# Queries from rows that are not normalised, scaled behind the product

## The chip, the cores and the metric

The kernel runs on all 8 cores of one Trainium2 chip, as one program with different data on each core. A core has five engines with their own instruction queues: TensorE (PE; its weight loads are listed as PEld), VectorE (DVE), ScalarE (ACT), GpSimd (POOL) and SyncE (SP, which here only issues DMAs). They meet through semaphores. An engine runs its own queue strictly in the order in which it was written, so an instruction that waits holds up all behind it. The metric is the device time of the slowest core in microseconds. The kernel before takes 110.25 us (median of 3 runs, 110.06 to 110.29).

## The reference, cut to what matters

Four sequences of 512 rows of 128 features (float32) go through two layers; each layer is a cross-attention to 32 context rows (16 heads of 8 features) and a mixture of experts. The first layer is the one that the change touches most:

```
n = layernorm(x)                       # (x - mean) / sqrt(var + 1e-5), no scale, no shift
q = n @ Wq.T + bq                      # heads of 8 features
k, v = ctx @ Wk.T + bk, ctx @ Wv.T + bv
x = x + tanh(g0) * (softmax(q k^T / sqrt(8), masked) v) @ Wo.T + bo
x = x + tanh(g1) * experts(layernorm(x))    # 8 experts, each takes the 256 rows that like it best of all 2048
x = x + tanh(g2) * attention(layernorm(x), ctx)
x = x + tanh(g3) * (2 shared + the best 4 of 16 experts)(layernorm(x))
```

In the first mixture each expert chooses among all 2048 rows. So every core must do the first attention and the router for all four sequences; from there on it keeps its own 256 rows.

## The kernel before, in words

A sequence of 512 rows is a batch b (0 to 3, the core's own one first), and has four tiles of 128 rows. Work is cut into stages that are named by two letters and two numbers. Each engine has a list of stages written out by hand (the table `ORDER`, lines 83 to 114), and the program issues them in that order. A stage of one name appears in the list of each engine that has a part in it. Eight PSUM banks are shared out by `bank_uses`: it numbers the uses of each bank in TensorE's order, and every stage waits until the use before its own has been read.

The stages that the steps of the prediction need, layer one, batch b:

- LS:0:b statistics of the raw rows (VectorE, lines 1071 and 1074), RS:0:b the inverse deviation `rstd` (ScalarE, 481 and 482).
- LA:0:b (VectorE, 1095): four products (x - mean) * rstd into `XN`. LN:0:b (TensorE, 703): four transposes of XN into bank TP; ScalarE copies them to `XT` (490). Q:0:b (TensorE, 670): `wq0` times XT into bank PQ; ScalarE adds the bias twice, into `QR` (508) and `QT` (511).
- K:0:0 (TensorE, 655) the keys of all batches; VectorE makes `kcol` (1340), and spreads it to block matrices, KR:0:b (361) and KH:0:0 (1344).
- M0:0:b the mask as rows of numbers (VectorE, 1152). V:0:0 the values (TensorE 691, VectorE 1140 and 1144), which use `ctx4`, C4:0:0 (VectorE, 1330).
- SM:t:b scores of tile t to find each row's largest (TensorE 724 and 725; VectorE takes the maximum, 1103); NM:0:b negates the maxima (1117, 1118), NT:0:b turns them (TensorE 734, ScalarE 524); ST:0:b the scores again, transposed, less the maximum (TensorE 746 and 751, ScalarE's exponentials 538).
- PV:0:b attends (TensorE 785 and 791; ScalarE's inverse sums 548 and 554), WG:0:b weighs (VectorE 1133), O:0:b projects and adds the raw rows (TensorE 805 and 808). O needs the raw transposed rows `XBT` with a bias on them, which GpSimd makes in place (XB:0:b, line 428).
- LS:1:b, RS:1:b, R0:0:b (VectorE, 1163 and 1167), RM, RE, RP: the router of layer one. PR:u:0 spreads probabilities of the own rows (TensorE 843), CM:u:0 compares with them (VectorE 1196), RK ranks (TensorE 853). PX and TT:0:b turn the probabilities (TensorE 834, ScalarE's copy `TAB`, 596); CS, FL, PK count and flag (VectorE); F1 and F2 sum the flags (TensorE 871, 877).
- UP0:i and DN:i are the experts' products (TensorE 886 and 898, ScalarE's SiLU 561), BD and Z the weighing and the sum (VectorE 1267 and 1269, ScalarE 571, TensorE 917 to 925).

Layer two, on 256 rows: WR:2 and WR:3 prepare its router (678, 682), K:1 its keys, KH:1:0 their block matrix (GpSimd, line 455), WQ:1 and KW:1:0 (TensorE 650 and 662; ScalarE copies KW's result twice, 517 and 518) fold the query weights into the keys. Then LN:2, SM:4, XT, NT:1, ST:1 (761 to 767), PV:1, O:1 (825, 827), LN:3, UP1 (940), TG, SG, DN1.

ID:n:m stands for m products of zeros on TensorE (line 911), with no use. There are three of them: ten and six at the start, two ahead of LN:3:0.

SP issues the loads in a fixed order (lines 382 to 407). The small weights are one array in six parts: EARLY, QUERIES, MASKING, PROJECT, LAYER1, CHOICE. Everything that starts the kernel (identity, keys' weights, context) lies in EARLY, and `wq0` in QUERIES.

Of the kernel before, what the change touches and what calls it, by code (L numbers as in the profile page):

```python
# [63 lines left out]
NW = _at  # L64
BITS16 = ("mask_rows", "shift_rows", "ident16", "max_rows", "gate_rows", "expert", "same_expert", "band", "tie_break")
W_PARTS = [W_COLS[_n][0] for _n in ("gates", "wq0", "shift_rows", "wo0", "wk1", "tie_break")] + [NW]
# [23 lines left out]
        UP0:10:0 UP0:11:0 DN:2:0 F1:0:0 DN:6:0 DN:3:0 WR:2:0 DN:7:0 DN:5:0 F2:0:0 Z:0:0 Z:1:0 V:1:0 LN:2:0  # L90
        LN:2:1 SM:4:0 WR:3:0 XT:0:0 SM:4:1 NT:1:0 ST:1:0 NT:1:1 ST:1:1 XT:0:1 PV:1:0 PV:1:1 O:1:0 O:1:1
        ID:11:2 LN:3:0 UP1:0:0 TG:0:0 UP1:1:0 LN:3:1 UP1:2:0 SG:1:0 SG:0:0 DN1:8:0 TG:0:1 UP1:0:1 UP1:1:1
        DN1:4:0 SG:0:1 UP1:2:1 DN1:5:0 DN1:0:0 DN1:3:0 DN1:2:0 SG:1:1 DN1:6:0 DN1:1:0 DN1:8:1 DN1:7:0 DN1:3:1
        DN1:1:1 DN1:0:1 DN1:2:1 DN1:6:1 DN1:4:1 DN1:5:1 DN1:7:1""",
    "scalar": """
        RS:0:0 LN:0:0 RS:0:1 Q:0:0 LN:0:1 Q:0:1 NT:0:0 ST:0:0 RS:0:2 PV:0:0 LN:0:2 NT:0:1 RS:1:0 ST:0:1 RS:0:3
        LN:1:0 RE:0:0 Q:0:2 PV:0:1 LN:0:3 UP0:0:0 Q:0:3 UP0:1:0 PR:0:0 UP0:2:0 PR:1:0 PR:2:0 UP0:3:0 NT:0:2
        UP0:4:0 RS:1:1 ST:0:2 TT:0:0 NT:0:3 WD:0:0 PV:0:2 PR:3:0 ST:0:3 RS:1:2 RK:0:0 RE:1:2 KW:1:0 PV:0:3
        TT:0:1 UP0:5:0 UP0:6:0 RS:1:3 RT:0:0 RE:3:3 UP0:7:0 TT:0:2 UP0:8:0 UP0:9:0 TT:0:3 UP0:10:0 UP0:11:0
        BD:0:0 BD:1:0 RS:2:0 RS:2:1 LN:2:0 LN:2:1 XT:0:0 NT:1:0 NT:1:1 ST:1:0 ST:1:1 XT:0:1 PV:1:0 PV:1:1  # L100
        RS:3:0 R1:0:0 RS:3:1 LN:3:0 R1:0:1 UP1:0:0 LN:3:1 UP1:2:0 UP1:1:0 UP1:0:1 UP1:1:1 UP1:2:1""",
    "vector": """
# [1425 lines left out]
```

## Time and profile before

| | us |
|---|---|
| median of 3 runs | 110.25 |
| the profiled execution, its own time | 110.54 |
| its span on the slowest core (core 4) | 108.8 |
| spans of the 8 cores | 106.7 to 108.8 |
| mean granted clock of the 8 cores | 1.000 on cores 0 and 6, 0.984 on the six others |
| busy: TensorE, VectorE, ScalarE, GpSimd | 97.7, 78.7, 62.0, 11.6 |

The profile is of one execution; its span runs from the first to the last instruction of a core, and its own time is 1.7 us longer. Starts and durations below are in us from the span's start. A row of a timeline gives start, duration, engine, line, operation, tile written and tiles read, shapes and count, and in brackets how long the engine had idled and for whom. TensorE's records overlap, since their ends are modelled: products of one run follow each other faster than their durations say. A row of the chain of waits gives start, the time that the piece adds to the chain, and what it is. A window row gives busy time and count of each engine in a stretch, the granted clock of TensorE (1.00 is 2.4 GHz, 0.50 is 1.2 GHz), the share of the DMA engines and GB/s.

### The profile page before, as it was taken

The page shows a single profiled execution, that of the slowest core. Times are in us where ns is not written, and L with a number is a line of the kernel's source. Part 1 is how long each engine was busy: PE and PEld are TensorE (multiplying, and loading weights), DVE is VectorE, ACT ScalarE, POOL GpSimd, SP SyncE. Part 2 cuts the span into 40 slices and gives each one's busy share as a digit, 9 for nine tenths or more (in the row PEclk, how much of TensorE's full clock was granted, in tenths as well). Part 3 has the DMA queues.
Part 4 walks back from the last instruction along what each step waited for, and adds up shares of the span by engine and source line. Part 5 has one row for each costly group of instructions (what it writes and reads, how often), then busy time and mean ns, then how long its engine had stood idle before and what let it go on. Part 6 is the DMA issues. An engine that isn't in the chain of part 4 may idle for free.

```text
span 108.8 us, 1899 instructions; the slowest of 8 cores (106.7 to 108.8 us)
## 1 busy us (share of the span) xinstructions
PE 97.7 (90%) x617; PEld 63.9 (59%) x617; DVE 78.7 (72%) x286; ACT 62.0 (57%) x136; POOL 11.6 (11%) x20
## 2 busy tenths in 40 slices
PE   6997978799899999979999899999795899689991
PEld 2243633338326567543772698888692686378890
DVE  5199989999998899689878467479497701887331
ACT  4024547470899967589935996960256226583500
POOL 3010008995000000040000000000000000000000
PEclk9999999999999999999999999999999669999999
DMA  2999999998210000000000000000000000000001
GB/s 58 195 260 224 335 309 285 359 356 264 95 47 34 3 0 0 6 0 0 0 3 0 0 6 0 0 0 0 0 0 0 6 0 0 0 3 0 6 13 35
DMA packets 3473, 7.89 MB, mean 73 GB/s; under 512 B 402, under 2 KB 1330, under 8 KB 3464
## 3 DMA queue, kind: packets, MB, share of 16 engines
q1 hardware_dynamic: 3464, 7.78, 24.2%
q8 instruction: 5, 0.08, 0.3%
q14 instruction: 4, 0.03, 0.1%
HBM read 7.65 MB, written 0.13 MB: 72 GB/s over the span
## 4 chain that ended last, share of the span: by engine, by line
PE 56%; DVE 16%; ACT 4%; issue 3%; DVEq 0%
PE bank L898 10%; PE bank L886 4%; PE bank L965 4%; PE bank L940 3%; PE bank L761 3%; PE bank L805 3%; PE bank L785 3%; PE bank L808 3%; DVE XN L1095 3%; PE bank L724 3%; PE bank L791 2%; DVE stats L1071 2%; DVE acc L1269 2%; PE bank L746 2%; PE bank L725 2%
## 5 line engine op out<-in xcount | busy, mean ns | idle before, releaser
L1103 DVE TENSOR_REDUCE mx<-bank 128x16 f32<-128x512 f32 x18 | 11.9, 681 | 1.4 <-PE bank L725 1.3
L898 PE MATMUL bank<-wdn,MID 128*128 128x256 f32 (+1 forms) x48 | 11.2, 382 | 0.0
L898 PEld LDWEIGHTS bank<-wdn,MID 128*128 128x128 f32 (+1 forms) x48 | 8.9, 190 | 1.2
L469 ACT ACT_TABLE_LOAD x7 | 9.0, 1283 | 0.1
L538 ACT ACTIVATE PT<-bank 128x512 f32<-128x512 f32 x16 | 8.3, 602 | 0.9 <-PE bank L751 0.9
L1133 DVE TENSOR_TENSOR AT<-bank,AT 128x512 f32<-128x512 f32 (+1 forms) x6 | 3.3, 556 | 7.3 <-ACT AT L554 7.2
L724 PE MATMUL bank<-KR,QR 128*128 128x512 f32 x16 | 8.1, 524 | 0.0
L481 ACT ACTIVATE log_var<-mv,eps 128x4 f32<-128x4 f32 (+1 forms) x12 | 3.6, 297 | 7.7 <-DVE mv L1074 7.5
L911 PE MATMUL bank<-idle 128*128 128x512 bf16 x18 | 6.9, 542 | 1.1 <-POOL idle L415 1.1
L1196 DVE SCALAR_TENSOR_TENSOR beats<-PRW,P,W 128x256 bf16<-128x256 f32 x16 | 7.4, 526 | 0.0
L886 PE MATMUL bank<-XT,wup 128*128 128x256 f32 (+1 forms) x24 | 7.1, 390 | 0.0
L725 PE MATMUL bank<-W,shift 128*128 128x512 bf16 x18 | 7.0, 390 | 0.0
L805 PE MATMUL bank<-W,XBT 128*128 128x136 f32 x32 | 6.4, 280 | 0.4 <-ACT TAB L596 0.4
L703 PE MATMUL bank<-W,XN 128*128 128x128 f32 x22 | 4.7, 291 | 2.2 <-DVE XN L1095 2.1
L428 POOL TENSOR_SCALAR XBT<-XBT,bo_col 128x512 f32<-128x512 f32 x4 | 6.4, 1611 | 0.2 <-POOL bo_col L437 0.2
L524 ACT ACTIVATE shift<-bank 32x512 bf16<-32x512 bf16 (+1 forms) x6 | 2.8, 472 | 6.3 <-PE bank L734 6.3
L1071 DVE BATCH_NORM_STATS2 stats<-bank 128x6 f32<-128x128 f32 x20 | 5.0, 289 | 1.8 <-PE bank L808 1.7
L808 PE MATMUL bank<-W,AT 128*128 128x136 f32 x32 | 6.3, 279 | 0.0
L1224 DVE TENSOR_SCALAR_CACHE_REDUCE unread<-TAB,cuts 128x512 bf16<-128x512 f32 (+1 forms) x8 | 5.2, 673 | 1.4 <-ACT TAB L596 1.3
L703 PEld LDWEIGHTS bank<-W,XN 128*128 128x128 f32 x22 | 2.8, 140 | 5.6 <-issue 3.9
L1095 DVE TENSOR_SCALAR XN<-X,mv,rstd 128x128 f32<-128x128 f32 x18 | 5.6, 369 | 0.3 <-ACT rstd L482 0.2
L805 PEld LDWEIGHTS bank<-W,XBT 128*128 128x128 f32 x32 | 5.1, 190 | 1.0 <-issue 0.8
(181 smaller groups left out, 210.9 us busy)
## 6 DMA issues: line engine op xcount, KB each, us to landing
XBT<-in_x_t SPq DMA_DIRECT2D x4, 256.0 KB, 12.5
wdn<-in_w_down SPq DMA_DIRECT2D x2, 512.0 KB
X<-in_x SPq DMA_DIRECT2D x3, 256.0 KB, 11.7
wup<-in_w_up SPq DMA_DIRECT2D x1, 682.0 KB, 9.5
W<-in_weights SPq DMA_DIRECT2D x1, 620.5 KB, 11.7
wdn<-in_w_dn SPq DMA_DIRECT2D x1, 576.0 KB, 21.0
wup<-in_w_up SPq DMA_DIRECT2D x1, 576.0 KB, 17.3
W<-in_weights SPq DMA_DIRECT2D x1, 456.0 KB, 12.6
```

Source lines behind the costliest of these rows:

```text
L469: act.preload_act_table_set(name)
L538: act.activation(PT[:, b % 2, c, :], bank[k][:], ACT.Exp).then_inc(read_out[k], 1)
L703: ins = pe.transpose(bank[k][:, 128 * j:128 * j + 128], rows, ident)
L724: pe.matmul(bank[k][:], rows, KR[:, at, :], start=True, stop=False)
L725: fill(k)(pe.matmul(bank[k][:], masks, w16("mask_rows"), start=False, stop=True))
L805: pe.matmul(o, XBT[:, S * b + 128 * j:S * b + 128 * j + 128], w("ident", E0), start=True, stop=False)
L808: ins = pe.matmul(o, AT[:, b % 2, t], w("wo0", E0), start=False, stop=True)
L886: fill(k)(pe.matmul(bank[k][0:fn, 0:OWN], wup[:, g, f0:f0 + fn], XT1[:, 0, :], start=True, stop=True))
L898: ins = pe.matmul(bank[k][:, 2 * D * (g % 2):2 * D * (g % 2) + 2 * D], MID[0:rows_in, NF * g + f, 128 * j:128 * j + 128], wdn[0:rows_in, f ...
L1095: dve.tensor_scalar(out_rows, rows, mv[:, t, 0:1], rstd[:, t:t + 1], ALU.subtract, ALU.mult)\
L1103: dve.tensor_reduce(mx[:, at, :], bank[k][:].rearrange("p (h k) -> p h k", h=H), AX_X, ALU.max)\
L1196: dve.scalar_tensor_tensor(beats[:, e, j, :], PRW[:, e, :], P0[:, j, e:e + 1], ties[:, j, :], ALU.subtract, ALU.is_lt).then_inc(beats_done, 1)
```

## The change

The layernorm has no scale and no shift, so its product with the weights can be taken in another order. With C = I - 1/128 (all ones), q = rstd * (x C Wq.T) + bq. The changed kernel does this in layer one:

- WC:0:0, new: TensorE multiplies `centre` with `wq0`, ScalarE copies the result to `WQC`. `wq0` is moved from the part QUERIES into EARLY for that.
- Q:0:b multiplies WQC with the raw transposed rows, which now have a tile of their own, `XR`; it waits for their load and no longer for XT. GpSimd reads XR and writes XBT.
- LN:0:b transposes `rstd`, one column spread over 128 columns by the read pattern, so that the bank holds each row's inverse deviation in all partitions; ScalarE copies that to `QN`. It waits for rstd instead of for XN.
- LA:0:b is one product of VectorE instead of four: the bank of Q times QN, into QN. ScalarE adds the bias from QN, in SBUF, into QR and QT.
- KH:1:0, the block matrix of layer two's keys, is VectorE's and no longer GpSimd's.
- The raw rows of batches 0 and 1 are loaded much earlier: batch 0 behind EARLY, batch 1 behind the second batch of X. The second half of the first batch of X goes ahead of EARLY.
- All four lists of ORDER are new. WR:2 goes from the experts into the first attention, KW:1:0 from the middle to behind F2, WR:3 ahead of V:1. The idle products are 14 and 2 at the start, and 3 ahead of NT:1:0 (`ID:1:3`); the two ahead of LN:3:0 are gone.

```diff
-W_PARTS = [W_COLS[_n][0] for _n in ("gates", "wq0", "shift_rows", "wo0", "wk1", "tie_break")] + [NW]
+W_PARTS = [W_COLS[_n][0] for _n in ("gates", "mask_rows", "shift_rows", "wo0", "wk1", "tie_break")] + [NW]
...
-        ID:0:10 K:0:0 ID:1:6 LN:0:0 Q:0:0 V:0:0 SM:0:0 SM:1:0 LN:0:1 SM:2:0 SM:3:0 Q:0:1 NT:0:0 ST:0:0 WR:0:0
+        ID:0:14 K:0:0 WC:0:0 ID:11:2 LN:0:0 Q:0:0 WR:0:0 SM:0:0 SM:1:0 SM:2:0 SM:3:0 WR:1:0 LN:0:1 V:0:0
...
-        XN = sb("XN", [128, DEPTH, TB, D])
-        XT = sb("XT", [128, DEPTH, S])
+        XR, WQC = sb("XR", [128, B * S]), sb("WQC", [128, D])
+        QN = sb("QN", [128, DEPTH, S])
...
             sp.dma_start(X[:, 0:half, :], x[0][:, 0:half, :]).then_inc(x_in[0], 16)
+            sp.dma_start(X[:, half:TB, :], x[0][:, half:TB, :]).then_inc(x_rest_in, 16)
             weights_part(EARLY)
-            sp.dma_start(X[:, half:TB, :], x[0][:, half:TB, :]).then_inc(x_rest_in, 16)
+            raw_rows(0)
             weights_part(QUERIES)
             sp.dma_start(mask0[64:96, 0:S], mask_t0[0]).then_inc(mask_in[0], 16)
             sp.dma_start(X[:, TB:2 * TB, :], x[1]).then_inc(x_in[1], 16)
+            raw_rows(1)
             weights_part(MASKING)
             weights_part(PROJECT)
-            raw_rows(0)
...
+            def centred_query_weights():
+
+                pe.wait_ge(w_in[EARLY], 16)
+                pe.wait_ge(centre_done, 1)
+                may_fill(pe, TP, "WC", 0)
+                fill(TP)(pe.matmul(bank[TP][:, 0:D], centre[:], w("wq0"), start=True, stop=True))
...
-                is_read(pe, TP, "LN", 0, b)
+                pe.wait_ge(xt_in[b], 16)
+                is_read(pe, TP, "WC", 0)
                 may_fill(pe, QUERY, "Q", b)
-                fill(QUERY)(pe.matmul(bank[QUERY][:], w("wq0"), XT[:, b % DEPTH, :], start=True, stop=True))
+                fill(QUERY)(pe.matmul(bank[QUERY][:], WQC[:], XR[:, S * b:S * b + S], start=True, stop=True))
...
-                    rows = XN[:, b % DEPTH, j, :] if a == 0 else XN1[:, a - 1, j if a == 1 else b, :]
+                    if a == 0:
+                        pe.wait_ge(rstd_done[(a, b)], 1)
+                        rows = spread(rstd[:, column(a, b, j)], 1, 128)
...
             def normalise(a, b):
+                if a == 0:
+                    is_full(dve, QUERY, "Q", b)
+                    is_read(dve, TP, "LN", a, b)
+                    dve.tensor_tensor(QN[:, b % DEPTH, :], bank[QUERY][:], QN[:, b % DEPTH, :], ALU.mult)\
+                        .then_inc(read_out[QUERY], 1)
+                    return
...
+                elif name == "KH" and a == 1:
+                    is_read(dve, PQ, "K", 1)
+                    dve.tensor_tensor(KH[1][:].rearrange("p (h k) -> p h k", h=H), spread(w("headcol"), 2, SK),
+                                      spread(kcol[:, 1, 0:SK], 1, H), ALU.mult).then_inc(kh1_done, 1)
```

How the orders stand, at three places. The first is the start, on TensorE, before (idle products, keys, transposes of XN, queries, values, first scores):

```order
L911 MATMUL bank<-idle 128x512 x10
L655 MATMUL bank<-W 128x128
L911 MATMUL bank<-idle 128x512 x6
L703 MATMUL bank<-W,XN 128x128 x4
L670 MATMUL bank<-XT,W 128x512
L691 MATMUL bank<-W,ctx 128x128 x4
L724 MATMUL bank<-KR,QR 128x512
```

The same place on TensorE after the change (L674 is WC, L718 the transposes of rstd, L681 the queries, L689 the router's weights, L739 the first scores):

```order
L926 MATMUL bank<-idle 128x512 x14
L660 MATMUL bank<-W 128x128
L674 MATMUL bank<-W,centre 128x128
L926 MATMUL bank<-idle 128x512 x2
L718 MATMUL bank<-W,rstd 128x128 x4
L681 MATMUL bank<-XR,WQC 128x512
L689 MATMUL bank<-W,centre 128x8
L739 MATMUL bank<-KR,QR 128x512
```

Fourteen idle products now stand ahead of the keys, where there were ten; the values have gone to behind the maxima's scores.

The second place is in the middle, on VectorE, around the projection of batch 1: before, the last maxima of batch 3 are negated, then come the statistics LS:1:1 (L1071, L1074) and at once the router R0:0:1 (L1163, L1167), then keys, PX and comparisons (L1196):

```order
L1117 TENSOR_SCALAR nm<-mx 128x4x16
L1118 SCALAR_TENSOR_TENSOR nm<-mx,nm 128x4x16
L1071 BN_STATS stats<-bank 128x6 x4
L1074 BN_AGGR mv<-stats 128x2 x4
L1163 TENSOR_TENSOR LG<-bank,rstd 128x16 x2
L1167 TENSOR_TENSOR LG<-LG,W 128x32
L1340 TENSOR_SCALAR kcol<-bank,scaled 128x128
L354 TENSOR_SCALAR PX<-P 128x512
L1196 SCALAR_TENSOR_TENSOR beats<-PRW,P,W 128x256 x8
```

The same place on VectorE after (L1088 and L1091 are the statistics, L1136 and L1137 negate, L1215 compares, L1182 and L1186 are R0:0:1):

```order
L1088 BN_STATS stats<-bank 128x6 x4
L1091 BN_AGGR mv<-stats 128x2 x4
L1136 TENSOR_SCALAR nm<-mx 128x4x16
L1137 SCALAR_TENSOR_TENSOR nm<-mx,nm 128x4x16
L1215 SCALAR_TENSOR_TENSOR beats<-PRW,P,W 128x256 x4
L1182 TENSOR_TENSOR LG<-bank,rstd 128x16 x2
L1186 TENSOR_TENSOR LG<-LG,W 128x32
L1215 SCALAR_TENSOR_TENSOR beats<-PRW,P,W 128x256 x8
```

R0:0:1, which is the reader that sets bank PQ free, has gone behind the negation and four comparisons. On TensorE the next user of that bank is now PR:2:0, in its queue two stages behind O:0:1.

The third place is the end of layer one's experts, on TensorE, before (L898 the last experts' products, L877 is F2, L917 to L925 the sums Z:0 and Z:1, L691 the values of layer two):

```order
L898 MATMUL bank<-wdn,MID 128x256 x6
L877 MATMUL bank<-flag,ones 128x8
L917 MATMUL bank<-X,W 128x128
L923 MATMUL bank<-GO,W 128x128 x4
L925 MATMUL bank<-acc,W 128x128
```

The same place on TensorE after (L892 is F2, L667 is KW, L932 to L940 the first sum):

```order
L913 MATMUL bank<-wdn,MID 128x256 x12
L892 MATMUL bank<-flag,ones 128x8
L667 MATMUL bank<-KH,WQA 128x512
L932 MATMUL bank<-X,W 128x128
L938 MATMUL bank<-GO,W 128x128 x4
L940 MATMUL bank<-acc,W 128x128
```

KW stands between F2 and the first sum, and no longer between the ranks and PV:0:3.

## Rows read from the trace of the kernel before

**Rows 1.** Windows: busy us and count of each engine, granted clock, DMA share, GB/s
```profile
5.40:12.60 7.20, 6.36 (x27) 3.52 (x27) 6.86 (x31) 3.08 (x8) 0.53 (x1) 1.00 1.00 262
12.60:33.20 20.60, 18.43 (x117) 8.86 (x115) 19.53 (x70) 12.18 (x27) 9.10 (x8) 1.00 0.75 245
33.20:77.50 44.30, 43.13 (x266) 29.57 (x265) 33.70 (x115) 31.85 (x58) 1.16 (x1) 1.00 0.01 3
```

**Rows 2.** Chain of waits, where it goes over to TensorE, and the product KW
```profile
29.69 1.10 PE bank L670 x2
...
56.70 1.10 PE bank L662 x2
```

**Rows 3.** Timeline of the start: idle products, keys, batch 0 up to its first maxima
```profile
1.09 4.45 PE L911 MATMUL bank<-idle 128*128 128x512 bf16 x10 [1.09 <-POOL idle L415]
5.46 0.79 PE L655 MATMUL bank<-W 128*128 128x128 f32 x2
7.59 1.11 DVE L1095 TENSOR_SCALAR XN<-X,mv,rstd 128x128 f32<-128x128 f32 x4 [0.17 <-ACT rstd L482]
9.82 1.10 PE L670 MATMUL bank<-XT,W 128*128 128x512 f32 x2 [0.73 <-issue]
10.96 0.69 ACT L508 ACTIVATE QR<-bank,W 128x512 fp32r<-128x512 f32 x1 [0.49 <-PE bank L670]
12.59 1.28 DVE L1103 TENSOR_REDUCE mx<-bank 128x16 f32<-128x512 f32 x2
12.73 0.60 PE L703 MATMUL bank<-W,XN 128*128 128x128 f32 x4
```

**Rows 4.** DMA issues: the parts EARLY and PROJECT, KB, us to landing
```profile
W<-in_weights SPq DMA_DIRECT2D x1, 221.0 KB, 4.3
W<-in_weights SPq DMA_DIRECT2D x1, 136.0 KB, 7.4
```

**Rows 5.** Groups by form: VectorE's product of a bank with an SBUF tile
```profile
L1133 DVE TENSOR_TENSOR AT<-bank,AT 128x512 f32<-128x512 f32 x4 | 2.7, 687 | 1.3 <-ACT AT L554 1.3
```

**Rows 6.** Timeline: four products XN of batch 2, and batch 2's first scores
```profile
22.05 1.61 DVE L1095 TENSOR_SCALAR XN<-X,mv,rstd 128x128 f32<-128x128 f32 x4
33.20 0.48 PE L724 MATMUL bank<-KR,QR 128*128 128x512 f32 x1
```

**Rows 7.** Timelines of GpSimd and VectorE, and the tile KR (ns min/median/max)
```profile
18.29 3.33 POOL L428 TENSOR_SCALAR XBT<-XBT,bo_col 128x512 f32<-128x512 f32 x2 [0.17 <-POOL bo_col L437]
19.52 0.68 DVE L361 TENSOR_TENSOR KR<-W,kcol 128x512 fp32r<-128x512 f32 x1
L361 DVE TENSOR_TENSOR KR<-W,kcol x4: 675/682/686, 10.4 to 30.4; 128x512 fp32r<-128x512 f32 x4
```

**Rows 8.** Chain behind O:0:1, then timelines of VectorE and ScalarE in the middle
```profile
44.62 1.07 PE bank L746 x8
45.70 0.97 PE bank L751 x4
39.71 1.67 DVE L1196 SCALAR_TENSOR_TENSOR beats<-PRW,P,W 128x256 bf16<-128x256 f32 x4
45.19 0.38 DVE L1074 BATCH_NORM_AGGREGATE mv<-stats 128x2 f32<-128x6 f32 x4
63.72 1.28 ACT L469 ACT_TABLE_LOAD   x1
```

**Rows 9.** Timeline of ScalarE: a copy of KW, the weighing GO, layer two's first deviation
```profile
58.33 0.59 ACT L518 ACTIVATE KW<-bank 128x512 f32<-128x512 f32 x1
78.14 2.18 ACT L571 ACTIVATE GO<-bank,G 128x128 f32<-128x128 f32 x8 [5.53 <-DVE G L1257]
81.52 0.29 ACT L481 ACTIVATE log_var<-mv,eps 128x1 f32<-128x1 f32 x1 [1.21 <-DVE mv L1074]
```

**Rows 10.** Clock: windows on core 4, then on core 6; idle products ahead of LN:3:0
```profile
86.00:87.00 1.00, 1.00 (x5) 1.00 (x6) 0.43 (x3) 0.20 (x1) 0.00 (x0) 0.50 0.00 0
...
86.00:87.00 1.00, 1.00 (x13) 0.82 (x12) 0.00 (x0) 0.07 (x1) 0.00 (x0) 1.00 0.00 0
...
93.44 0.59 PE L911 MATMUL bank<-idle 128*128 128x512 bf16 x2
```

More of the change, by code:

```diff
@@ L90 @@
[L90 to L94, printed above, removed]
@@ L95 @@
-    "scalar": """
[L96 to L101, printed above, removed]
@@ new lines @@
+        NT:0:0 ST:0:0 Q:0:1 PV:0:0 SM:0:1 WR:2:0 SM:1:1 LN:0:2 SM:2:1 SM:3:1 O:0:0 NT:0:1 ST:0:1 LN:0:3 Q:0:2
+        PV:0:1 SM:0:2 SM:1:2 LN:1:0 Q:0:3 UP0:0:0 SM:2:2 UP0:1:0 PR:0:0 SM:3:2 UP0:2:0 SM:0:3 UP0:3:0 SM:1:3
+        SM:2:3 PR:1:0 SM:3:3 NT:0:2 UP0:4:0 O:0:1 ST:0:2 NT:0:3 PR:2:0 PV:0:2 PR:3:0 ST:0:3 O:0:2 RK:0:0
+        TT:0:0 PV:0:3 RT:0:0 K:1:0 DN:0:0 UP0:5:0 TT:0:1 UP0:6:0 UP0:7:0 UP0:8:0 O:0:3 WQ:1:0 DN:1:0 UP0:9:0
+        TT:0:2 DN:4:0 UP0:10:0 TT:0:3 UP0:11:0 DN:2:0 F1:0:0 DN:6:0 DN:3:0 DN:7:0 DN:5:0 F2:0:0 KW:1:0 Z:0:0
@@ L328, in build @@
         kr_done, qr_done = [sem(f"kr_done{b}") for b in range(B)], [sem(f"qr_done{b}") for b in range(B)]
+        qt_done = [sem(f"qt_done{b}") for b in range(B)]
         lns = [(0, b) for b in range(B)] + [(1, b) for b in range(B)] + [(a, j) for a in (2, 3) for j in range(OT)]
@@ L427, in raw_rows @@
                 at = slice(S * b, S * b + S)
-                pool.tensor_scalar(XBT[:, at], XBT[:, at], bo_col[:, 0:1], None, ALU.add).then_inc(xb_done, 1)
+                pool.tensor_scalar(XBT[:, at], XR[:, at], bo_col[:, 0:1], None, ALU.add).then_inc(xb_done, 1)
             for name, a, b in pool_order:
@@ L488, in normalised @@
                     if b >= DEPTH:
[L489 to L490 removed]
+                        is_read(act, QUERY, "Q", b - DEPTH)
+                    act.activation(QN[:, b % DEPTH, :], bank[TP][:], ACT.Copy).then_inc(read_out[TP], 1)
                 elif a == 1:
@@ L580, in _ @@
                     keys()
+                elif name == "WC":
+                    is_full(act, TP, "WC", a)
+                    act.activation(WQC[:], bank[TP][:, 0:D], ACT.Copy).then_inc(read_out[TP], 1)
                 elif name == "Q":
@@ L700, in turn @@
                 for j in range(tiles):
-                    pe.wait_ge(xn_done[(a, b)], j + 1)
-                    rows = XN[:, b % DEPTH, j, :] if a == 0 else XN1[:, a - 1, j if a == 1 else b, :]
+                    if a == 0:
+                        pe.wait_ge(rstd_done[(a, b)], 1)
+                        rows = spread(rstd[:, column(a, b, j)], 1, 128)
+                    else:
+                        pe.wait_ge(xn_done[(a, b)], j + 1)
+                        rows = XN1[:, a - 1, j if a == 1 else b, :]
                     ins = pe.transpose(bank[k][:, 128 * j:128 * j + 128], rows, ident)
@@ L1081, in normalise @@
             def normalise(a, b):
+                if a == 0:
[4 more added lines that the diff above has]
+                    return
                 dve.wait_ge(var_done[(a, b)], 1)
                 dve.wait_ge(rstd_done[(a, b)], 1)
-                if a == 0:
-                    if b >= DEPTH:
-                        is_full(dve, TP, "LN", 0, b - DEPTH)
-                    pairs = [(XN[:, b % DEPTH, j, :], X[:, TB * b + j, :]) for j in range(TB)]
-                elif a == 1:
+                if a == 1:
                     dve.wait_ge(x1_done, 1)
```

58 lines of the change are left out of this document (31 added, 27 removed).

## The prediction, made before the changed kernel ran

> **What bounds the kernel now.** I read the windows first, then the chain of waits, then the timelines of the places that the change touches. The windows show two regimes [rows 1]. From 12.6 to 33.2 us VectorE is busy for 19.53 of 20.60 us, TensorE for 18.43: VectorE's list sets the pace. From 33.2, where batch 2's first scores begin [rows 6], to 77.5, where layer one's experts end, TensorE is busy for 43.13 of 44.30 us: its own work sets the pace, and its visible waits sum to 1.2. The chain goes over from VectorE to TensorE at 29.69 [rows 2] and stays there, a few pieces apart. Behind 77.5 short steps follow each other in a row, and one thing more counts: on core 4 the granted clock is 0.50 at 86 us, on core 6 it is 1.00 [rows 10], and the two cores' spans are 108.8 and 106.7.
>
> So an edit is worth its time if it shortens VectorE's list ahead of 33.2, or takes work or waits off TensorE's list between 33.2 and 77.5.
>
> **The start.** Before, batch 0 goes: XN at 7.59, queries at 9.82, QR from 10.96 to 11.65, first maximum at 12.59 [rows 3]. The new order begins with 14 idle products. Ten take 4.45 from 1.09, the clock being low; four more end at about 7.1, if they run at the pace of the ten or a little faster. EARLY landed when K began, at 5.46 [rows 3], after 4.3 us for 221 KB [rows 4]. It now has 64 KB more of its own and 128 KB of X ahead of it: at 262 GB/s [rows 1] 0.73 later, at 6.2. So the idle products, not the load, hold the keys. From 7.1: keys and WC 0.8 (the keys alone took 0.79 at the low clock [rows 3], at the high one half), WC's copy by ScalarE beside two idle products, about 0.4, four transposes 0.60 and the queries 1.10 less overlap, to 9.5. QN is a product of a bank with SBUF, 0.69 [rows 5], to 10.2; QR 0.69, to 10.9. First scores at 10.95 instead of 11.7. VectorE, after QN, still has the mask and LS:0:1 to do (1.8 in all, which before were ahead of this point or at 11.1), so its first maximum comes at 12.0 instead of 12.59: gain 0.6. The transposes of rstd cost what those of XN did: same shape, and no longer paced by XN.
>
> **VectorE's list from the first maximum to batch 2's.** Taken out: XN of batch 2, 1.61 [rows 6], XN of batch 3, 1.11 like batch 0's [rows 3], three short steps of the gates' tanh 0.5, one copy 0.15. Put in: two QN, 1.38 [rows 5], the copy of the context (C4) 0.4, WR:2's copy 0.15. Together 1.45 less. With the 0.6 the list could reach batch 2's maxima 2.05 earlier. But QN of batch 2 stands near the end of that stretch, and behind it come ScalarE's 0.69 and the scores, which TensorE can't start without it. Walking the three lists there, I lose 0.75 of the 2.05: batch 2's first scores at 31.9 instead of 33.2 [rows 6]. Gain 1.3. Least: 0, if the start gains nothing and QN of batch 2 waits. Most: 2.05.
>
> **From there to the end of the experts.** TensorE loses KW, 1.10 [rows 2], and WR:2, 0.1; it gets LN:1:0, 0.2, which before lay ahead. Of its 1.2 of waits I suppose that all go, since the stages that waited have moved. New ones come:
>
> - PR:2 waits for R0:0:1, the reader of bank PQ. Behind O:0:1 TensorE has the scores ST:0:2, 1.07 and 0.97 [rows 8], and one turn, 2.3 together. VectorE has the last statistics and aggregates (0.38 for these [rows 8], 0.95 in all), the negation 0.43, four comparisons 1.67 [rows 8] and R0, 3.2 together. Wait 0.9.
> - TT:0:2 and UP0:11 wait for ScalarE, which between O:0:3 and the last SiLU has two table loads of 1.28 [rows 8]. Before, six expert products and more stood between; now two short stages and DN:1 do. About 0.4 and 0.4.
> - UP0:3 waits for a SiLU behind a table load, about 0.2.
>
> That is 1.9. Least 0.7, if ScalarE is never late; most 3.2, if its table loads come as late again. Gain here: 1.10 + 0.1 - 0.2 + 1.2 - 1.9 = 0.3.
>
> KH:1:0 on VectorE, one product like KR's 0.68 [rows 7], lies where VectorE is busy for 33.70 of 44.30 us [rows 1], and KW needs it 17 us later: nothing. KW itself now lies behind F2, where TensorE waits for the weighing GO, from 78.14 on for 2.18 us [rows 9]: hidden. ScalarE's two copies of KW, 0.59 each [rows 9], stand between GO's end, 80.3, and the deviation at 81.52 [rows 9]: they fill 1.2 us of idle time with nothing to spare. If KW came 0.5 late, layer two would be 0.5 late.
>
> **The tail.** The maxima of layer two are negated 0.2 earlier, since WR:3 is out of the way, but three idle products stand ahead of the turn NT:1:0, at the high clock 0.65, and end when the turn starts now. LA:3:0 comes about 0.1 earlier, WG:1:1 about 0.6 later, neither on the experts' path for long. I take 0, with 0.5 either side, for one fall of the clock as before.
>
> **Sum.** 1.3 + 0.3 + 0 = 1.6. Against the profiled execution's own 110.54 that is 108.94. The median of the runs is 0.29 lower than that execution, so 108.65: I predict 108.7. The likeliest case's own range is 107.9 to 109.5.
>
> **One rule that speaks against the start.** GpSimd's XBT of batch 0 now runs at about 7.4 to 9.0, beside VectorE's KR and KH, where before GpSimd was idle. In the trace KR at 19.52 lies inside GpSimd's 18.29 to 21.62, and takes 0.68; all four KR take 675 to 686 ns [rows 7]. XN of batch 2, beside the same GpSimd work, took 1.61 instead of 1.11 [rows 3, 6], so there is contention for that form, which the change removes. The Trainium skill, SBUF — State Buffer, section "Who interferes with whom", says that a VectorE instruction with two SBUF inputs, as KR and KH are, contends with a GpSimd instruction that reads SBUF, and that the later one waits for the whole other instruction. By that rule KR would not start before 9.0; the trace's KR does not agree with it.
>
> **Rivals.**
>
> - *KR and KH wait for GpSimd.* Its place is 7.7 to 9.0, its price 1.3 there, of which 0.45 is covered by the wait for the queries: QN 0.85 later, all behind it too. 109.5. For it: XN's 1.61; against it: KR's 0.68. Chance 0.07.
> - *PROJECT comes late.* WR:1 on TensorE waits for that part and holds up batch 1's transposes, the values and batch 0's turn. It took 7.4 us to land [rows 4], and 512 KB of raw rows now go ahead of it, 2.0 at 250 GB/s [rows 1]. By this it lands around 13.4, and is wanted at 13.7; VectorE's own work covers some 0.5 more. Beyond 14.2 each us costs one. 109.5 to 110.3. Chance 0.09.
> - *The clock falls twice, and the kernel is slower.* Two idle products, 0.59 of TensorE's work at 93.44 [rows 10], stood in a stretch in which TensorE mostly waits, and are gone. If the granted clock falls behind that stretch to 0.50, as it does at 86 us now, the last experts run at 1.2 GHz for some us. Cores 4 and 6 differ by 2.1 in their spans, of which I put 1.6 to the clock; and the three products ahead of NT:1:0, if they meet the low clock, hold it up by 0.5. 108.7 + 2.1 = 110.8. It decides from a price of 1.6 on. For it: six of eight cores have a mean clock of 0.984 already, and theirs fell behind a stretch in which TensorE often waited, as it does here. Against it: the projections O:1 are spread further apart now, and the three new products may stop the first fall. Chance 0.24. (The Trainium skill, TensorE: Matmul & The Clock Gate, section "What's actually happening", has the low rate as the default, which activity releases; the rows of core 4 agree with it, and by it fewer idle products ahead of LN:3:0 speak against the change.)
> - *The clock falls nowhere.* The three idle products do on all cores what chance does on core 6: 108.7 - 1.4 = 107.3. Eight cores must all escape. Chance 0.11.
> - *TensorE's new waits stay small,* since each of them hangs on a difference of two sums: 0.7 instead of 1.9, 107.5. Chance 0.09.
>
> **Numbers.** The forecast keeps 0.40. Two runs of this kernel can be told apart from about 0.2% (0.22 us) on. Faster by more: 0.39 of the forecast, 0.11 and 0.09 of the two better cases, 0.06 of the GpSimd case, 0.04 of the late load, 0.01 of the clock: 0.70. Slower by more: 0.18 of the clock case, 0.02 of the late load: 0.20. The rest, 0.10, lies within 0.2%. The range 107.1 to 110.9 leaves out the outer halves of the clock cases and little else; what is unknown in the list of VectorE (0 to 2.05) and in TensorE's waits (0.7 to 3.2) lies in it.
>
> **What would show it.** In the changed kernel's profile: the first scores of batch 0 at 10.95 and VectorE's first maximum at 12.0; the queries not waiting for the raw rows; four QN of about 0.69; batch 2's first scores at 31.9; a wait of TensorE of about 0.9 ahead of PR:2 and smaller ones ahead of TT:0:2 and UP0:11; F2 at 75.9; KW within TensorE's wait for GO, and the first deviation of layer two not later than 4.0 behind F2; the granted clock 0.50 on most cores for one stretch, near NT:1:0, and 1.00 in the last experts. I am wrong if the first maximum is not before 12.59, if F2 is at 77 or later, or if the clock is low anywhere behind LN:3:0.

## The result, and the profile of the changed kernel

The changed kernel takes 0.9891 of the time of the kernel before, 95% interval 0.9863 to 0.9919, about 1.2 us less. Executions in which one die was over 1% longer at a lower granted clock are left out of the ratios and counts, here and below; 13 of the changed kernel's 22 are, 12 of them with no more than one to three low stretches on a core such as those described below, so the ratio flatters the change: over all executions but the longest of each kernel (118.48 and 119.77) the means are 109.87 and 110.43, a ratio of 0.995. By the ratio of 0.9891 the 110.25 of before become 109.05. The execution that was profiled took 108.66 (before: 110.54). Its slowest core is core 3:

```profile
span 106.9 us, 1896 instructions; the slowest of 8 cores (104.5 to 106.9 us)
PE 97.6 (91%) x620; PEld 64.3 (60%) x620; DVE 76.4 (72%) x275; ACT 61.9 (58%) x137; POOL 10.5 (10%) x19
PEclk9999959999999999999999999999999999999999
```

These are lines of its page. The 5 in the row of the granted clock is new: a low stretch in the sixth fortieth, 13 to 16 us, where the kernel before had none, and none at 85 us, where core 4 of before had one [rows 10]. So a comparison of the two slowest cores mixes the work with the clock. I therefore cut each core's timeline at five places that both kernels have: the first maximum of batch 0, batch 2's first scores, F2, layer two's first maximum and LN:3:0.

| stretch, us | before, eight cores | after, eight cores |
|---|---|---|
| start to first maximum | 11.99 to 12.60, median 12.38 | 11.30 to 13.19, median 12.31 |
| to batch 2's first scores | 20.36 to 20.62 | 19.77 to 19.90 on six; 21.24 and 21.30 on cores 3 and 1, clock low from 13 and 12 us on |
| to F2 | 44.28 to 44.31 | 43.53 to 43.56 |
| to layer two's first maximum | 6.86 to 6.88 | 6.87 to 6.88 |
| to LN:3:0 | 8.94 on two; 10.19 to 10.50 on six, clock low from 85 us on | 8.79 to 8.90 on all |
| to the end | 14.08 to 14.15 | 14.02 to 14.05 on six; 15.49 and 15.17 on cores 2 and 6, clock low from 92 and 93 us on |

With the clock up everywhere a median core of these two profiles gains 0.07 + 0.77 + 0.75 + 0.14 + 0.06 = 1.8. What the clock takes back differs by core, and the slowest core sets the time. These are the windows of core 3 at its low stretch and behind layer two's maximum, then of core 2 behind O:1 and at 13.2 us (columns as in [rows 1], the granted clock third from the end):

```profile
13.20:16.40 3.20, 3.20 (x11) 2.28 (x12) 2.46 (x6) 0.00 (x0) 0.90 (x1) 0.50 1.00 352
...
84.40:88.70 4.30, 4.22 (x43) 3.25 (x41) 1.63 (x6) 1.29 (x4) 0.00 (x0) 1.00 0.00 0
...
91.60:94.90 3.30, 3.30 (x17) 3.24 (x16) 1.49 (x10) 2.42 (x5) 0.00 (x0) 0.50 0.00 0
...
13.20:16.40 3.20, 3.20 (x28) 2.22 (x27) 3.00 (x8) 1.18 (x2) 0.49 (x1) 1.00 1.03 348
```

A busy time of 3.20 of 3.20 with eleven products looks like a well-fed engine. It is a slow one: 0.50 is 1.2 GHz, and on core 2, at 2.4 GHz there, the same window holds 28 products, though in part of other stages.

The start of core 3 answers [rows 3]: TensorE, VectorE, GpSimd, in order of time.

```profile
1.08 5.75 PE L926 MATMUL bank<-idle 128*128 128x512 bf16 x14 [1.08 <-POOL idle L416]
6.85 0.16 DVE L1346 TENSOR_TENSOR scaled<-W 128x4 f32<-128x4 f32 x1 [1.49 <-DMA W<-in_weights]
6.90 0.53 POOL L434 TENSOR_SCALAR centre<-W 128x128 f32<-128x128 f32 x1 [5.55 <-DMA W<-in_weights]
7.58 0.46 PE L674 MATMUL bank<-W,centre 128*128 128x128 f32 x2 [0.23 <-POOL centre L434]
8.90 1.02 PE L681 MATMUL bank<-XR,WQC 128*128 128x512 f32 x2
9.96 0.69 DVE L1102 TENSOR_TENSOR QN<-bank,QN 128x512 f32<-128x512 f32 x1 [0.69 <-PE bank L681]
11.46 0.49 PE L739 MATMUL bank<-KR,QR 128*128 128x512 f32 x1 [0.37 <-ACT QR L509]
12.38 1.28 DVE L1122 TENSOR_REDUCE mx<-bank 128x16 f32<-128x512 f32 x2
```

Three engines wait for EARLY, which lands at 6.8. On the eight cores it lands at 5.46 to 7.17, and the first scores follow 4.6 to 4.9 behind on all but core 2 (5.1). On cores 1 and 2 the idle products end last, behind a landing at 5.5; on five others the keys wait for the load, and on core 5 WC does, through `centre`. On core 7 the idle products end at 5.8, and the keys come here:

```profile
6.72 0.49 PE L660 MATMUL bank<-W 128*128 128x128 f32 x2 [0.96 <-DMA W<-in_weights]
```

The stretch from the first maximum to batch 2's first scores, on core 7, where the clock is up (the second window of [rows 1] for before; VectorE is the third engine):

```profile
12.24:32.02 19.78, 18.83 (x122) 10.24 (x120) 18.39 (x64) 12.48 (x28) 5.64 (x6) 1.00 0.78 258
```

The middle of core 3: its window (against 43.13 of 44.30 in [rows 1]) and TensorE's waits in it, which sum to 1.3.

```profile
33.62:77.17 43.55, 42.25 (x262) 29.08 (x261) 33.20 (x116) 30.64 (x57) 0.00 (x0) 1.00 0.01 3
...
PE bank L858 <- DVE LG L1182: 0.6, 1, 0.6
PE bank L901 <- ACT MID L563: 0.6, 2, 0.4
```

And the end of the experts, F2, KW and layer two's first deviation (TensorE, then ScalarE; before: [rows 9]):

```profile
77.17 0.17 PE L892 MATMUL bank<-flag,ones 128*128 128x8 bf16 x1
77.20 1.10 PE L667 MATMUL bank<-KH,WQA 128*128 128x512 f32 x2
81.20 0.29 ACT L482 ACTIVATE log_var<-mv,eps 128x1 f32<-128x1 f32 x1 [0.23 <-DVE mv L1091]
```

The deviation starts 4.03 behind F2, as it did before (77.49 to 81.52).

### The profile page after: what moved, and what is told of

Read it like the earlier page. It is cut to its first block, busy times and chain, and to the rows that moved or that the text cites. A ratio compares the mean times of both kernels' runs of the same rounds, so it can differ in the third digit from the quotient of the medians.

```text
span 106.9 us, 1896 instructions; the slowest of 8 cores (104.5 to 106.9 us)
## 1 busy us (share of the span) xinstructions
PE 97.6 (91%) x620; PEld 64.3 (60%) x620; DVE 76.4 (72%) x275; ACT 61.9 (58%) x137; POOL 10.5 (10%) x19
## 4 chain that ended last, share of the span: by engine, by line
PE 67%; DVE 11%; ACT 11%; DMA 5%; issue 3%; SPq 1%; POOL 1%; DVEq 0%
PE bank L913 6%; PE bank L739 5%; PE bank L800 5%; DMA W<-in_weights 5%; PE bank L955 5%; PE bank L806 4%; PE bank L740 4%; PE bank L980 4%; ACT L470 4%; PE bank L718 3%; PE bank L681 3%; PE bank L761 3%; PE bank L901 3%; PE bank L766 3%; PE bank L823 3%
## 5 line engine op out<-in xcount | busy, mean ns | idle before, releaser
L739 PE MATMUL bank<-KR,QR 128*128 128x512 f32 x16 | 8.8, 569 | 0.8 <-DVE mx L1122 0.5
L740 PE MATMUL bank<-W,shift 128*128 128x512 bf16 x18 | 7.5, 419 | 0.0
L1088 DVE BATCH_NORM_STATS2 stats<-bank 128x6 f32<-128x128 f32 x20 | 5.0, 290 | 3.4 <-PE bank L823 2.8
L429 POOL TENSOR_SCALAR XBT<-XR,bo_col 128x512 f32<-128x512 f32 x4 | 6.8, 1706 | 0.7 <-DMA XR<-in_x_t 0.7
L1215 DVE SCALAR_TENSOR_TENSOR beats<-PRW,P,W 128x256 bf16<-128x256 f32 x16 | 6.6, 478 | 0.0
L800 PE MATMUL bank<-PT,VB 128*32 128x512 f32 (+1 forms) x48 | 6.1, 498 | 0.0
L806 PE MATMUL bank<-PT,W 128*32 128x512 f32 (+1 forms) x48 | 5.9, 486 | 0.0
L955 PE MATMUL bank<-XT,wup 128*128 128x128 f32 x36 | 5.0, 286 | 0.4 <-ACT XT L502 0.4
## 6 DMA issues: line engine op xcount, KB each, us to landing
wdn<-in_w_dn SPq DMA_DIRECT2D x1, 576.0 KB, 21.2
```

What stands on the lines that cost most here:

```text
L739: pe.matmul(bank[k][:], rows, KR[:, at, :], start=True, stop=False)
L740: fill(k)(pe.matmul(bank[k][:], masks, w16("mask_rows"), start=False, stop=True))
L800: ins = pe.matmul(bank[kv][32 * c:32 * c + 32, 0:n], values, rows, start=True, stop=True, tile_position=(0, 32 * c))
L806: ins = pe.matmul(bank[ks][32 * c:32 * c + 32, at:at + n], w("ones_blk"), rows, start=True, stop=True, tile_position=(0, 32 * c))
L955: ins = pe.matmul(bank[k][:, 128 * n:128 * n + 128], wup1[:, 128 * f:128 * f + 128], XT1[:, 2, 128 * j:128 * j + 128], start=True, stop=True)
```

## The experiments

In each, the stretches of the table are read again on all eight cores.

**Where the clock falls in the tail.** Three kernels. The first puts the tail's idle products back where they were:

```diff
- ... XT:0:0 ID:1:3 NT:1:0 ... O:1:0 O:1:1 LN:3:0
+ ... XT:0:0 NT:1:0 ... O:1:0 O:1:1 ID:8:2 LN:3:0
```

> The changed kernel with its tail's idle products placed as before: none ahead of the turn NT:1:0, two ahead of LN:3:0. Theory A, the three idle products ahead of NT:1:0 are what keeps the granted clock up there: the low stretch of about 3.4 us comes back at 83 to 88 us on most cores, and from layer two's first maximum to LN:3:0 it takes 10.3 instead of 8.8; the last stretch, from LN:3:0 on, is 14.0 on every core; ratio to the kernel before 0.995 to 1.00. Theory B, the new order of the tail's other work keeps it up: 8.8 on every core, and ratio about 0.985. Either way the low stretch behind LN:3:0, seen on two cores at 91.6 to 96.2, should be gone if two idle products there prevent it.

Measured: ratio 0.9993 (0.9933 to 1.0053). To LN:3:0 it takes 10.17 to 10.26 on five cores and 8.79 to 8.80 on three; the last stretch 14.01 to 14.05 on all. Core 5, the stretch of NT:1:0 and the one that held LN:3:0:

```profile
83.90:87.30 3.40, 3.04 (x17) 2.71 (x17) 1.14 (x5) 0.27 (x1) 0.00 (x0) 0.50 0.02 5
91.00:96.00 5.00, 4.24 (x26) 3.04 (x26) 3.83 (x22) 3.68 (x13) 0.00 (x0) 1.00 0.00 0
```

Theory A holds for five of the eight cores: where the products stand decides where the clock falls, and by the ratio their old places cost about the whole gain. The second adds the three products to the kernel before (`SM:4:1 NT:1:0` becomes `SM:4:1 ID:2:3 NT:1:0`):

> The kernel before with three idle products ahead of NT:1:0 and nothing else changed. Theory A: no core has a low clock at 84 to 88 us; from layer two's first maximum to LN:3:0 8.9 to 9.1 on all eight cores, where it was 10.2 to 10.5 on six; the slowest core ends about 1.4 earlier, ratio 0.987. Theory B: six or so cores keep 10.3, and the time is that of the kernel before or 0.2 longer, ratio 1.000 to 1.002.

Measured: 0.9953 (0.9906 to 1.0001). Six cores take 9.16 to 9.18, so the products cost 0.23 where the clock holds (8.94 without them); two take 10.70 and 10.73, their clock falling at 84.4 and 84.7; of the spans on which the ratio rests 28 of 32 are at the full clock. Between the theories: the products help and are not enough there. The third keeps both sets in the changed kernel (`O:1:1 LN:3:0` becomes `O:1:1 ID:8:2 LN:3:0`):

> The changed kernel with two idle products more, ahead of LN:3:0, where they stood before; the three ahead of NT:1:0 stay. Theory A, idle products stop the falls of the clock in the tail: 8.8 and 14.0 on all cores for the two stretches of the tail, only a fall at about 13 us may be left; ratio about 0.985. Rival, the fall only moves on to another quiet stretch: about as many cores as in the changed kernel (four of eight) have a low stretch somewhere; ratio 0.989 as in the changed kernel.

Measured: 0.9852 (0.9798 to 0.9905). To LN:3:0 8.79 to 8.90, to the end 14.01 to 14.04, on all eight cores. Three still fall, at 12.1 to 13.5, and take 21.2 to 21.3 to batch 2's first scores. In the tail theory A holds; the rival has the early fall, which was there already.

**Idle products at the start too.** TensorE waits 0.78, 0.37 and 0.46 between the queries and the third score block; the kernel puts products there, and keeps the two ahead of LN:3:0:

```diff
- ... Q:0:0 WR:0:0 SM:0:0 SM:1:0 SM:2:0 SM:3:0 ...
+ ... Q:0:0 ID:2:3 WR:0:0 ID:3:1 SM:0:0 SM:1:0 ID:4:2 SM:2:0 SM:3:0 ...
```

> The changed kernel with idle products at three places of the start (three ahead of WR:0:0, one ahead of the first scores, two ahead of the third score block, where TensorE waited 0.78, 0.37 and 0.46) and two ahead of LN:3:0. Theory: idle TensorE at 7 to 13 us lets the granted clock fall at 12 to 16 us, so it now stays up: from the first maximum to batch 2's first scores 19.8 on all eight cores (21.2 on those that fell), 8.8 and 14.0 in the tail, no core with a mean clock under 1; the slowest core 106.5, ratio to the kernel before about 0.975. Rival: the early fall has nothing to do with these waits (it comes from the idle start or the loads), three of eight cores still fall, ratio 0.985 as with the tail's products alone.

Measured: 0.9771 (0.9734 to 0.9809). Not one core falls, in the profiled execution or in the others on which the ratio rests: 48 of 48 spans at the full clock, mean 105.32. TensorE's timeline on core 0, then its windows at the three places where a clock had fallen:

```profile
9.04 0.81 PE L926 MATMUL bank<-idle 128*128 128x512 bf16 x3
9.98 0.39 PE L689 MATMUL bank<-W,centre 128*128 128x8 f32 x2
...
12.00:16.50 4.50, 4.46 (x32) 2.69 (x30) 4.30 (x10) 1.41 (x4) 0.61 (x1) 1.00 1.01 320
83.00:88.00 5.00, 4.93 (x65) 3.87 (x67) 1.23 (x5) 2.08 (x7) 0.00 (x0) 1.00 0.00 0
90.00:96.00 6.00, 5.08 (x37) 3.99 (x39) 4.70 (x32) 4.58 (x14) 0.00 (x0) 1.00 0.02 4
```

The theory holds. On four cores the way from the first maximum to batch 2's first scores is 20.1 to 20.9 all the same. On core 7, where it is longest, VectorE's timeline has a wait for batch 2's X rows:

```profile
20.07 0.87 DVE L1088 BATCH_NORM_STATS2 stats<-X 128x6 f32<-128x128 f32 x4 [0.78 <-DMA X<-in_x]
```

**The load.** EARLY goes ahead of the second half of batch 0's X, and VectorE uses it ahead of the statistics:

```diff
+            weights_part(EARLY)
             sp.dma_start(X[:, half:TB, :], ...).then_inc(x_rest_in, 16)
-            weights_part(EARLY)
-        LS:0:0 SC:0:0 TH:0:0 K:0:0 ...
+        SC:0:0 TH:0:0 LS:0:0 K:0:0 ...
```

> The changed kernel with the part EARLY loaded ahead of the second half of batch 0's X rows, and VectorE's first use of it (scaled, tanh) ahead of the statistics. Theory: EARLY's landing bounds the start; with 128 KB less ahead of it, it lands 0.5 earlier (median over the cores 6.1 instead of 6.6), and the first maximum comes 0.3 to 0.5 earlier (median 11.9 instead of 12.3); ratio about 0.986. Rival: the statistics of the second half become the bound, since their deviations feed the turn LN:0:0: the first maximum stays at 12.3, ratio 0.989.

Measured: 0.9919 (0.9873 to 0.9965): no gain over the changed kernel. EARLY lands at a median of 5.4 instead of 6.6, and the first maximum comes at 12.46 instead of 12.31. With the idle products added:

> Both together: the idle products of the start and the tail, and EARLY ahead of the second half of X. Theory: no low clock on any core, and the start 0.3 to 0.5 earlier; slowest core 106.1, ratio about 0.971. Rival: with the load first, TensorE waits at another place of the start and the clock falls there again; ratio 0.98 to 0.985.

Measured: 0.9741 (0.9706 to 0.9777); no core falls, 40 of 40 spans. EARLY lands at 5.3 in the median and the first maximum is still at 12.27 (11.62 in the profile with the idle products alone, where EARLY lands at 6.1), so the second half of the theory fell with the theory of the run before. Core 1 of this kernel, VectorE, ScalarE, TensorE:

```profile
5.52 0.16 DVE L1346 TENSOR_TENSOR scaled<-W 128x4 f32<-128x4 f32 x1 [2.28 <-DMA W<-in_weights]
6.25 0.87 DVE L1088 BATCH_NORM_STATS2 stats<-X 128x6 f32<-128x128 f32 x4
7.63 0.30 ACT L482 ACTIVATE log_var<-mv,eps 128x4 f32<-128x4 f32 x1 [1.91 <-DVE mv L1091]
8.07 0.26 ACT L585 ACTIVATE WQC<-bank 128x128 f32<-128x128 f32 x1
8.38 0.65 PE L718 MATMUL bank<-W,rstd 128*128 128x128 f32 x4 [1.24 <-ACT WQC L585]
```

The rival's number holds, by another path than it named: the statistics come later, ScalarE's deviation with them, and WC's copy is queued behind that. But the statistics are late by the edit's second half: VectorE idles for 2.28 until EARLY lands and takes all four of them behind its steps on EARLY, though the first two need only the half of X that is loaded first. The new load order with VectorE's old list was not run, so what EARLY's earlier landing alone is worth is not shown. This kernel has the lowest ratio of the study; its interval overlaps that of the idle products alone, and its cores take 105.44 in the mean, not less than their 105.32.

**The wait ahead of PR:2.** VectorE's list gets `R0:0:1 CM:0:0` instead of `CM:0:0 R0:0:1`:

> The changed kernel with VectorE's reader R0:0:1 of bank PQ ahead of the comparison CM:0:0 instead of behind it. Theory: TensorE's wait ahead of PR:2, 0.64, is on the path and shrinks by one comparison of 0.42 to about 0.2; from batch 2's first scores to F2 43.1 instead of 43.54; ratio to the kernel before about 0.985. Rival: the comparisons come later by as much, and the work that needs them makes TensorE wait instead, so the stretch stays at 43.5 and the ratio at 0.989.

Measured: 0.9829 (0.9779 to 0.9879), which is the theory's number, and yet the theory is wrong: to F2 it takes 43.53 to 43.55, as without the edit. Core 4: TensorE's turn and PR:2, ScalarE's exponentials, and what the products of PV:0:2 waited for (us, times).

```profile
43.99 0.40 PE L749 MATMUL bank<-W,nm 128*32 128x128 bf16 x4
44.32 0.65 PE L858 MATMUL bank<-W,P 128*128 128x128 f32 x4
...
43.51 2.06 ACT L540 ACTIVATE PT<-bank 128x512 f32<-128x512 f32 x4
...
  ACT PT L540: 0.4, 1
```

The wait ahead of PR:2 is gone, and PV:0:2 behind it now waits for ScalarE's last exponential, which ends at 45.57. From the start of the turn to PR:3 it takes 3.48 with the edit (43.99 to 47.47) and 3.48 without it (45.31 to 48.79 on core 4 of the changed kernel): the 0.64 lay in front of a wait that takes up as much. The rival's 43.5 came, though by the exponentials and not by the comparisons that it named. A ratio from four executions of a kernel whose clock falls on a varying number of cores can't tell 0.4% apart; the stretch can.

**Two moves that should take both waits away.** On top of the idle products, VectorE's KR:0:3 goes ahead of R0:0:0, ScalarE's exponentials ST:0:2 ahead of RS:1:1, and TensorE's PV:0:2 ahead of PR:2:

```diff
- V:  ... R0:0:0 RM:0:0 KR:0:3 LA:1:0 ...
+ V:  ... KR:0:3 R0:0:0 RM:0:0 LA:1:0 ...
- T:  ... NT:0:3 PR:2:0 PV:0:2 PR:3:0 ...
+ T:  ... NT:0:3 PV:0:2 PR:2:0 PR:3:0 ...
- S:  ... RS:1:1 ST:0:2 NT:0:3 PR:2:0 PV:0:2 PR:3:0 ...
+ S:  ... ST:0:2 RS:1:1 NT:0:3 PV:0:2 PR:2:0 PR:3:0 ...
```

> The changed kernel with all idle products of the start and the tail, and two moves. First, VectorE's KR:0:3 ahead of R0:0:0, where VectorE waits 0.58 for a deviation: by the theory that VectorE's list paces the stretch up to batch 2's first scores, it falls from 19.8 to 19.3. Second, ScalarE takes the four exponentials of ST:0:2 ahead of the deviation RS:1:1, and TensorE does PV:0:2 ahead of PR:2: by the theory that the wait of 0.64 ahead of PR:2 stands in front of a wait for ScalarE's last exponential, which costs as much, both go together, and from batch 2's first scores to F2 it takes 42.9 instead of 43.54. All told the slowest core 105.1 and ratio 0.966. Rivals: TensorE or ScalarE holds up the first scores anyway (19.8 stays); VectorE's comparisons, not the exponentials, are what comes last in the middle (43.5 stays); then ratio 0.977.

Measured: 1.0108 (1.0068 to 1.0148), slower. To F2 46.3 at least. Core 3, one row of VectorE and two of TensorE:

```profile
46.33 0.26 DVE L1182 TENSOR_TENSOR LG<-bank,rstd 128x16 f32<-128x16 f32 x2 [1.14 <-ACT rstd L483]
46.69 1.06 PE L800 MATMUL bank<-PT,VB 128*32 128x512 f32 x8 [1.99 <-issue]
50.56 0.65 PE L858 MATMUL bank<-W,P 128*128 128x128 f32 x4 [1.36 <-ACT PRW L604]
```

PV:0:2 fills bank SU, which holds half of O:0:1 until R0:0:1 has read it (it reads PQ and SU), and that read needs the deviation that I had put off; PR:3 then waits for a copy queued behind PV:0:2's. The first move did what it should and gained nothing: two cores have the old 19.77 and none less, for on core 2 VectorE now waits 0.42 for the queries ahead of QN, and TensorE is busy without a break up to the scores. In the changed kernel VectorE (18.39 of 19.78 on core 7) no longer paces the end of that stretch alone.

**KW back among the experts.** The first try put it right behind WQ:1:0 (copies behind RE:3:3):

> The changed kernel with the product KW:1:0 and its two copies put back among layer one's experts (behind WQ:1:0, TT:0:2 next) instead of behind F2. Theory: its 1.10 was all of the middle's gain but for small waits, and behind F2 it is hidden: from batch 2's first scores to F2 at least 44.6 instead of 43.54 (up to 45.8, if ScalarE's two copies, 1.2, hold up the copies of the tables too), and from F2 to layer two's first maximum still 6.87. Rival: the middle's gain came from the new order's waits alone, and KW fits into one of TensorE's waits for ScalarE there (0.6 in all): 44.0 to 44.2; or KW behind F2 cost something, and the stretch behind F2 falls below 6.87.

Measured: 114.82 and, in the profiled execution, 114.40; in that one to F2 47.04 on the one core whose clock holds there, up to 48.7 on the others; and behind F2 6.87 on seven cores, 7.03 on one. More than any theory, since the place was badly chosen: the view of TensorE's waits has one of 2.6 for WQA, VectorE's copy of WQ:1:0, which is queued behind a batch's statistics. The second puts KW ahead of UP0:11:0, its copies behind that expert's activations:

> The changed kernel with the product KW:1:0 ahead of the last expert's first product UP0:11:0 instead of behind F2; its copies by ScalarE behind that expert's activations. TensorE waits there for ScalarE for 0.43. Theory: ahead of F2 the product is on the path, less what that wait covers: from batch 2's first scores to F2 44.2 instead of 43.54, and behind F2 still 6.87. Rival 1: it costs all of 1.10, since the wait moves with it: 44.6. Rival 2: the experts wait for something else there and it costs nothing: 43.5.

Measured: 111.32 in one execution, to F2 45.39 to 45.42 on all cores, 1.86 more and above all three expectations, and 6.87 behind F2. TensorE's waits on core 0:

```profile
PE bank L667 <- ACT TAB L601: 1.0, 1, 1.0
PE bank L886 <- ACT KW L520: 0.2, 1, 0.2
PE bank L901 <- ACT MID L563: 0.2, 1, 0.2
```

KW's 1.10 is on the path, the wait of 0.43 that it should have filled is gone (0.18 of another is left), and two waits for ScalarE's readers of bank PQ, 1.0 and 0.2, came for it. Ahead of F2 KW costs at least its length at both places; behind F2 it costs nothing.

**Idle products alone, in the kernel before.** Three ahead of LN:2:0, one ahead of LN:2:1, two ahead of NT:1:0:

> The kernel before with idle products alone added at its quiet place: three ahead of LN:2:0, where TensorE waits 0.88, one ahead of LN:2:1, where it waits 0.37, and two ahead of NT:1:0, where it waits 0.37. Theory: the fall at 84 to 88 us is the only one of this kernel and comes from these waits, so every core keeps the full clock; from layer two's first maximum to LN:3:0 9.0 on all eight; cores of 107.0 to 107.6, ratio to the kernel before about 0.987. Together with the changed kernel with idle products everywhere, 0.977, this would leave about 0.010 to the change's own work. Rival: one core in five still falls, as with three products ahead of NT:1:0 alone, and since the slowest core sets the time the ratio stays at 0.995.

Measured: 0.9959 (0.9919 to 0.9998). In the profiled execution no core falls and all end at 106.8 to 107.4; of 88 spans 83 are at the full clock. The theory's mechanism holds. Its gain was put too high: with the fall gone the slowest core still ends at 107.4, and the rival's ratio came, though not its one core in five. 0.9771 by 0.9959 is 0.981, known to some 0.5%: with idle products in both, the change itself is worth some 1.9%. The spans at the full clock, 105.32 against 107.18 in the mean, say 1.7%.

## Why the prediction was right or wrong

The total was 108.7; 108.66 and, by the ratio, 109.05 were measured (109.87 in the mean of all executions but the longest), inside the range and on the side that was forecast. That is less than it seems: two steps were right, and errors of opposite sign in the others cancelled, which is luck. Two of the prediction's own three signs of being wrong came, F2 at 77.17 on core 3 and a low clock behind LN:3:0 on two cores.

- **The start: wrong.** The step "the idle products, not the load, hold the keys" failed: fourteen products end at 5.7 to 6.8, not 7.1, EARLY lands at 6.6 in the median, not 6.2, and on six of eight cores it is what the keys or, through GpSimd's `centre`, WC wait for. The keys themselves come earlier than forecast, at 6.7 in the median; what is longer is the way behind them, from the keys to the first scores 4.6 to 4.8 on these six cores and 4.0 on the two others, against the forecast's 3.85. The first maximum gains 0.07 in the median, not 0.6; core 3's 12.38 is below 12.59, but its own 12.34 of before shows the gain to be none. One profile says little here, as EARLY's landing scatters: with three more kernels that start alike (the changed kernel with the tail's old and with both sets of idle products, and with KW ahead of UP0:11) 32 cores have a median of 12.12 (11.14 to 13.93), and with the kernel before plus idle products 16 cores of the old start have 12.35 (11.99 to 12.60). The time of 12.0 was nearly met; the 12.59 that it was set against was a late core's.
- **VectorE's list: right in size.** 0.7 was left of 1.45 after the loss at QN of batch 2; measured 0.77 on the cores that keep the clock. The parts were not as said: VectorE's busy time fell by 1.1 (19.53 of [rows 1] to 18.39 on core 7), not 1.45, and TensorE's list holds the end of the stretch. No run takes the new order of the product and the new lists apart, so what each gave of the 0.77 is not shown. That the clock falls in this stretch, on two cores of eight, for 1.5 each, was not forecast. On core 3 it takes the term away: scores at 33.62 instead of 31.9. Four QN of 0.69 came as said.
- **The middle: direction right, size wrong.** 0.75 instead of 0.3. TensorE's work fell by 0.88 (43.13 to 42.25), near the 1.0 of the sum. The failed term is the new waits, 1.9: 1.3 came (0.64 ahead of PR:2, 0.43 ahead of UP0:11, 0.18 ahead of UP0:7, none ahead of TT:0:2). The walk to PR:2's wait was sound; that PV:0:2 behind it hangs on ScalarE, and on R0:0:1 by bank SU, was missed. The rival "new waits stay small" (0.7) came half way. F2 at 75.9 is the median core's 75.97, not core 3's 77.17.
- **KW behind F2: right,** and shown: 6.86 to 6.88 on every core of every kernel that has it there, and 4.03 to the deviation.
- **The tail: wrong.** "One fall of the clock as before" did not happen: 0 cores of 8 fall at NT:1:0, which gives back 1.5. Two fall in the last experts instead, at the place of the rival "falls twice" and for somewhat less than its 1.6 (15.2 and 15.5 instead of 14.0). Its other half, a fall kept at NT:1:0, did not come, so the kernel isn't slower. The case "falls nowhere" needs all eight cores; four of them escaped.
- **KR and KH behind GpSimd: a quarter of the rival's price, and covered.** Core 1 (GpSimd, VectorE), then core 3's GpSimd:

```profile
6.96 1.57 POOL L429 TENSOR_SCALAR XBT<-XR,bo_col 128x512 f32<-128x512 f32 x1 [0.17 <-POOL bo_col L438]
7.16 1.03 DVE L362 TENSOR_TENSOR KR<-W,kcol 128x512 fp32r<-128x512 f32 x1
...
8.49 2.13 POOL L429 TENSOR_SCALAR XBT<-XR,bo_col 128x512 f32<-128x512 f32 x1 [0.35 <-DMA XR<-in_x_t]
```

Where XBT starts first, on cores 1 and 2, KR takes 1.03 and 1.07 instead of 0.69; where KR starts first, XBT takes 2.1 to 2.3 instead of 1.56. The wait for the queries covers it: QN starts 1.06 behind the start of the queries on core 1 as on core 5, where KR goes first. [Rows 7] held this already: GpSimd's 3.33 there are two instructions, 1.58 and 1.73, the second begun within KR; on core 1, where it begins behind KR, it takes 1.56. The Trainium skill, SBUF — State Buffer, section "Who interferes with whom", says that the one that comes later is blocked for the whole of the other instruction. The trace of the changed kernel agrees on who pays; on the amount it does not, 0.34 being far less than the 1.4 of XBT that were left.
- **PROJECT: in time.** It lands at 12.0 to 13.2 and WR:1 begins behind it on every core, at 13.2 to 15.1, so that rival did not come.

What I should have asked of the kernel before is how often its clock falls. One profiled execution showed six cores of eight. Over the executions measured beside the experiments 238 of 400 spans are at the full clock, mean 107.08, and 159 with one low stretch, 108.34. Of the changed kernel's 72 spans 25 are at the full clock, 105.36, and 44 with one, 106.56. A core gains 1.7 to 1.8 like for like; but more cores fall, in the profiled executions at two places instead of one, and the slowest of eight sets the time: 1.2 by the ratio, 0.6 by the means of all but the longest executions.

The Trainium skill, TensorE: Matmul & The Clock Gate, section "What's actually happening", has the low rate as the default state, which activity releases. The runs with idle products agree: 0.50 at a stretch without them, 1.00 in the same stretch with them.

## What to carry to other kernels

Cut every core's timeline at the same few places and compare stretch by stretch, with the granted clock beside it; the total of the slowest core hides a gain of 0.75 behind a fall of the clock of 1.5, and can show a gain that an edit did not make. When instructions are reordered, filler products belong to every place where TensorE now waits, the old places among them: here, moving them from one place to another moved the falls, and only products at all of them ended the falls. Ahead of counting a wait as a loss, look at what the next instruction behind it waits for.
